# Dense layers' steps: the norm of h on ScalarE, other places for the pieces, and the residual's product kept in PSUM

**Trace summary.** One profiled execution on the slowest core, in us unless ns is written; L12 is line 12 of the kernel. 1 busy time (PEld: TensorE's weight loads), 2 busy tenths in 40 slices (PEclk: granted clock), 3 DMA queues, 4 the chain that ended last, 5 costly groups with the idle time before them and its releaser, 6 DMA issues.

```text
span 899.9 us, 27464 instructions
## 1 busy us (share of the span) xinstructions
PE 782.9 (87%) x8108; PEld 435.0 (48%) x8108; DVE 735.6 (82%) x1814; ACT 637.7 (71%) x1350; POOL 541.2 (60%) x817
## 2 busy tenths in 40 slices
PE   3578887888878788799999999999999999999985
PEld 1223343343434344355555555555555555565555
DVE  4678889889978789788888888888888888889643
ACT  1227777777767677687787787787787787787761
POOL 5564577677654234447567567567567567565545
PEclk7558999999999999999999999999999999999999
DMA  3654434533434345565666665766665665665120
GB/s 120 212 171 133 155 113 131 160 112 125 147 95 132 108 143 174 149 190 172 204 193 168 204 191 167 205 191 171 201 191 170 203 190 173 199 181 178 47 94 13
DMA packets 189804, 141.21 MB, mean 157 GB/s; under 512 B 9492, under 2 KB 178580, under 8 KB 189732
## 3 DMA queue, kind: packets, MB, share of 16 engines
q1 hardware_dynamic: 187460, 139.03, 51.6%
q10 hardware_dynamic: 2272, 1.31, 0.5%
HBM read 99.10 MB, written 40.42 MB: 155 GB/s over the span
## 4 chain that ended last, share of the span: by engine, by line
POOL 31%; issue 28%; PE 21%; DVE 14%; POOLq 2%; ACT 2%; DMA 0%; DVEq 0%; ACTq 0%; SPq 0%
DVE nmax L918 6%; PE ps_c L1033 5%; PE ps_t L1059 5%; POOL parts L577 4%; POOL rem L576 4%; PE ps_m L1154 2%; POOL z L639 2%; POOL resid L630 2%; POOL h2t L623 2%; POOL z L638 2%; PE ps_f L1171 2%; POOL rstd_r L568 2%; PE ps_s L1063 1%; POOL nb L620 1%; POOL hT L608 1%
## 5 line engine op out<-in xcount | busy, mean ns | idle before, releaser
L918 DVE TENSOR_REDUCE nmax<-ps_s 128x2 f32<-128x512 f32 x768 | 504.2, 681 | 80.8 <-PE ps_s L1063 75.7
L705 ACT ACTIVATE prob<-ps_t 128x512 f32<-128x512 f32 x768 | 432.2, 601 | 128.9 <-PE ps_t L1059 116.2
L1059 PE MATMUL ps_t<-qst,kst 64*128 64x256 bf16 x1536 | 268.8, 276 | 53.0 <-DVE nmax L918 45.2
L1063 PE MATMUL ps_s<-kst,qst 64*128 64x256 bf16 x1536 | 275.9, 282 | 6.7 <-DVE nmax L918 6.4
L1033 PE MATMUL ps_c<-prob,vx 128*32 128x256 f32 x3072 | 211.3, 393 | 0.0
L1059 PEld LDWEIGHTS ps_t<-qst,kst 64*128 64x128 bf16 x1536 | 98.3, 95 | 228.7 <-DVE nmax L918 112.7
L1033 PEld LDWEIGHTS ps_c<-prob,vx 128*32 128x32 f32 x3072 | 83.3, 110 | 68.5 <-issue 32.7
L1063 PEld LDWEIGHTS ps_s<-kst,qst 64*128 64x128 bf16 x1536 | 97.4, 95 | 21.8 <-DVE nmax L918 14.7
L576 POOL TENSOR_TENSOR rem<-qk,parts 128x512 f32<-128x512 f32 x46 | 53.5, 1164 | 63.7 <-ACT parts L760 63.7
L1171 PE MATMUL ps_f<-y1T,wp 128*128 128x256 f32 x256 | 69.7, 394 | 3.3 <-ACT hid L735 2.7
L561 POOL TENSOR_TENSOR veps_f<-mv_f,epsc 128x2 f32<-128x2 f32 x32 | 6.3, 197 | 100.7 <-DVE mv_f L805 100.7
(11 more groups left out here) (152 smaller groups left out, 1131.2 us busy)
## 6 DMA issues: line engine op xcount, KB each, us to landing
qst<-qk_s SPq DMA_DIRECT2D x48, 512.0 KB, 4.1
kst<-qk_s SPq DMA_DIRECT2D x48, 512.0 KB, 5.2
wp<-wp_d SPq DMA_DIRECT2D x32, 579.0 KB, 4.0
qk_s<-parts SPq DMA_DIRECT2D x96, 192.0 KB, 3.7
qk_s<-parts SPq DMA_DIRECT2D x96, 128.0 KB, 3.7
rows<-row_d SPq DMA_DIRECT2D x32, 384.0 KB, 4.8
wq<-wq_d SPq DMA_DIRECT2D x32, 193.0 KB, 2.4
qk_s<-parts SPq DMA_DIRECT2D x96, 64.0 KB, 3.6
```

Of the source, the lines that this page charges most:

```text
L705: a.activation(prob[:, c % 8], ps_t[c % 2][:], ACT.Exp, scale=SCALE).then_inc(s_exp, 1)
L918: ve.tensor_reduce(nmax[:, (m if c >= LAG else m + 1) % 2, :, j], ps_s[c % 2][:].rearrange("p (t k) -> p t k", t=NT), AX.X, ALU.max, negat ...
L1059: scored = te.matmul(ps_t[c % 2][:, t * S:(t + 1) * S], kst[m][rows_o, r, t * P:(t + 1) * P], qst[m][rows_o, r], start=True, stop=True)
L1063: last = te.matmul(ps_s[c % 2][:, t * S:(t + 1) * S], qst[i][rows_o, r, t * P:(t + 1) * P], kst[i][rows_o, r], start=True, stop=True)
```

**Timings so far.**

| what | value |
|---|---|
| time, median of 3 | 903.4 us (903.05 to 905.59) |
| the profiled execution: its own time | 902.19 us |
| span of that execution in the profile | 899.9 us |
| PE busy | 782.9 us (87%) |
| DVE (VectorE) busy | 735.6 us (82%) |
| ACT (ScalarE) busy | 637.7 us (71%) |
| POOL (GpSimd) busy | 541.2 us (60%) |
| maxima, DVE, 768 times | 504.2 us, 681 ns each |
| exp, ACT, 768 times | 432.2 us, 601 ns each |

**Computes.**

```python
h = _layernorm(x, axis=-1) * (1 + ca) + sa
x = x + ga * attn(h)          # attn: xn = layernorm(h) * gamma + beta; qkv; softmax; W_out; + h
h = _layernorm(x, axis=-1) * (1 + cb) + sb
x = x + gb * moe(h)           # 2 of 4 encoder layers for each sequence, weighted sum
```

**Modification.** In dense steps the norm of h (h to xn) goes from VectorE, (h - mean) * rstd, to ScalarE, h * rstd + nmr, with nmr = -mean * rstd now made by GpSimd for h too. The table SLOTS_A places many pieces elsewhere. GpSimd makes z1 and x before h2t instead of behind it. The residual's first product is written back to PSUM (pv) where it went to x2 in SBUF. The met waits ahead of the steps become 56 pairs on ScalarE (none before) and 24 on VectorE (36 before). On TensorE a branch "head" is added that is always False and so makes no instruction; idle_work takes its bank as an argument.

```diff
@@ -71,21 +71,21 @@
 
 
 SLOTS_A = {
-    "v": 0, "last quad": 1, "context back": 2, "max turn": 5, "context turn": 7, "h turn": 8, "q, k": 11,
-    "out": 13, "x turn": 14,
-
-    "x norm": 0, "context": 1, "max row": 4, "even lanes": 7, "odd lanes": 9, "h out": 7, "context out": 11, "q out": 11,
-    "k out": 12, "x out": 14,
-
-    "vx": 1, "divide": 3, "h sums": 4, "h norm": 6, "norm": 7, "x sums": 12, "residual": 13, "sums": 15,
+    "v": 0, "last quad": 1, "context back": 3, "max turn": 5, "context turn": 7, "h turn": 8, "q, k": 11,
+    "out": 12, "x turn": 15,
+
+    "x norm": 0, "context": 1, "max row": 5, "even lanes": 5, "odd lanes": 8, "context out": 9, "h out": 9,
+    "q out": 11, "k out": 11, "x out": 15,
+
+    "vx": 1, "h sums": 4, "divide": 5, "h norm": 6, "norm": 9, "x sums": 9, "residual": 13, "sums": 14,
     "sums join": 15, "token sums": 15,
 }
 SLOTS_F = {
     "last quad": 1, "v": 2, "context back": 2, "x turn": 4, "max turn": 6, "hidden 0": 6, "context turn": 7,
     "q, k": 10, "hidden 1": 10, "out": 15, "ffn 0": 15, "ffn 1": 15,
 
-    "context": 1, "x out": 4, "max row": 7, "context out": 7, "even lanes": 8, "odd lanes": 10, "relu 0": 9, "q out": 11,
-    "k out": 13, "relu 1": 13,
+    "context": 1, "x out": 4, "max row": 7, "context out": 7, "even lanes": 8, "relu 0": 9, "odd lanes": 10,
+    "q out": 11, "k out": 13, "relu 1": 13,
 
     "last residual": 0, "norm": 3, "vx": 5, "divide": 5, "last join": 6, "last norm": 9, "residual": 15,
     "sums join": 15,
@@ -97,7 +97,7 @@
 
     "x norm": 0, "h out": 1, "q out": 2, "k out": 2,
 
-    "h sums": 0, "vx": 1, "h norm": 2, "x sums": 2,
+    "h sums": 0, "vx": 1, "h norm": 0, "x sums": 2,
 }
 SLOTS_NEXT = {"x sums": 5}
 
@@ -275,7 +275,7 @@
         veps = {n: sb(f"veps_{n}", [P, NT]) for n in NORMS}
         rstd = {n: sb(f"rstd_{n}", [P, NT]) for n in NORMS}
         minus = sb("minus", [P, NT])
-        nmr = sb("nmr", [P, NT])
+        nmr = {n: sb(f"nmr_{n}", [P, NT]) for n in NORMS}
         epsc = sb("epsc", [P, NT])
         halfc = sb("halfc", [P, NT])
         xh = sb("xh", [P, NT, D])
@@ -559,11 +559,11 @@
                 def rsqrt(n, count):
                     pool.wait_ge(s_var[n], count)
                     ch.link(g.tensor_tensor(veps[n][:], mv[n][:, :, 1], epsc[:], ALU.add))
-                    if n == "x":
-
-                        ch.link(g.tensor_tensor(nmr[:], mv[n][:, :, 0], minus[:], ALU.mult))
+                    if n == "x" or n == "h":
+
+                        ch.link(g.tensor_tensor(nmr[n][:], mv[n][:, :, 0], minus[:], ALU.mult))
                         ch.link(g.tensor_tensor(rstd[n][:], veps[n][:], halfc[:], ALU.pow))
-                        g.tensor_tensor(nmr[:], nmr[:], rstd[n][:], ALU.mult).then_inc(s_rstd[n], 1)
+                        g.tensor_tensor(nmr[n][:], nmr[n][:], rstd[n][:], ALU.mult).then_inc(s_rstd[n], 1)
                     else:
                         g.tensor_tensor(rstd[n][:], veps[n][:], halfc[:], ALU.pow).then_inc(s_rstd[n], 1)
 
@@ -606,14 +606,6 @@
                     ge(pool, s_vp, p)
                     alone(pool)
                     g.tensor_copy(hT[:], h2T[:, bass.ds(f.pb, 1)].rearrange("p b s -> p (b s)")).then_inc(s_hTf, 1)
-                if f.ffn == 'a':
-
-                    pool.wait_ge(s_xh2, z + 1)
-                    ge(pool, s_xTe, z)
-                    alone(pool)
-                    ch.link(g.tensor_tensor(h2t[:], xh2[:], modrow(f.fb, CB), ALU.mult))
-                    alone(pool)
-                    g.tensor_tensor(h2t[:], h2t[:], modrow(f.fb, SB), ALU.add).then_inc(s_h2, 1)
                 if f.ffn == 'f':
                     v, r = z - UA, (m + 2) % RING
 
@@ -660,6 +652,14 @@
                     ch.link(g.tensor_tensor(z1[:], z1[:], modrow(f.pb, GA), ALU.mult))
                     alone(pool)
                     g.tensor_tensor(at(x, f.pb), z1[:], at(x, f.pb), ALU.add).then_inc(s_z, 1)
+                if f.ffn == 'a':
+
+                    pool.wait_ge(s_xh2, z + 1)
+                    ge(pool, s_xTe, z)
+                    alone(pool)
+                    ch.link(g.tensor_tensor(h2t[:], xh2[:], modrow(f.fb, CB), ALU.mult))
+                    alone(pool)
+                    g.tensor_tensor(h2t[:], h2t[:], modrow(f.fb, SB), ALU.add).then_inc(s_h2, 1)
                 if f.ahead == 'a':
                     rsqrt("x", p + 2)
                 if f.prep and f.static and u < 0:
@@ -684,6 +684,15 @@
                 act.dma_start(spare, fill[:, which].rearrange("p n -> p () n").broadcast_to([P, 2, CW])).then_inc(s_zero, 16)
             act.wait_ge(s_c, 32)
             a.activation(csig[:, 0], cT[:], ACT.Exp, scale=-1.0).then_inc(s_csig, 1)
+            for _ in range(56):
+                act.wait_ge(s_c, 32)
+                alone(act)
+
+            def normalise(n, count, src, out, done):
+                act.wait_ge(s_rstd[n], count)
+                for t in range(NT):
+                    last = a.activation(out[:, t], src[:, t], ACT.Identity, bias=nmr[n][:, t:t + 1], scale=rstd[n][:, t:t + 1])
+                last.then_inc(done, 1)
 
             def norm_x(f, b):
 
@@ -691,7 +700,7 @@
                 ge(act, s_h, b)
                 for t in range(NT):
                     src = x[:, b, t] if f.static else x[:, bass.ds(f.pb, 1), t].rearrange("p b d -> p (b d)")
-                    last = a.activation(xh[:, t], src, ACT.Identity, bias=nmr[:, t:t + 1], scale=rstd["x"][:, t:t + 1])
+                    last = a.activation(xh[:, t], src, ACT.Identity, bias=nmr["x"][:, t:t + 1], scale=rstd["x"][:, t:t + 1])
                 last.then_inc(s_xh, 1)
 
             def body(f):
@@ -705,6 +714,9 @@
                         a.activation(prob[:, c % 8], ps_t[c % 2][:], ACT.Exp, scale=SCALE).then_inc(s_exp, 1)
                     if f.due(f.prep, "x norm", c) and not (f.static and -4 < u < 1):
                         norm_x(f, p)
+                    if f.due(f.prep, "h norm", c):
+                        ge(act, s_tp, p)
+                        normalise("h", p + 1, h, xn, s_xn)
                     if f.due(f.maxrow, "max row", c):
                         act.wait_ge(s_mT, q + 1)
                         ge(act, s_mld, 32 * q)
@@ -787,7 +799,7 @@
             ch.link(ve.tensor_scalar(csig[:, 1], csig[:, 0], 1.0, None, ALU.add))
             ch.link(ve.reciprocal(csig[:, 2], csig[:, 1]))
             ve.tensor_tensor(csig[:, 1], cT[:], csig[:, 2], ALU.mult).then_inc(s_sil, 1)
-            for _ in range(36):
+            for _ in range(24):
                 dve.wait_ge(s_csig, 1)
                 alone(dve)
 
@@ -903,7 +915,7 @@
                     if f.post == 'a' and f.due(f.post, "residual", c):
                         dve.wait_ge(s_op, w + 1)
                         dve.wait_ge(s_z, w + 1)
-                        x2_done = ch.mark(ve.tensor_tensor(x2[:], pv, mod[:, bass.ds(f.wb, 1), GA, :].broadcast_to([P, NT, D]), ALU.mult))
+                        x2_done = ch.mark(ve.tensor_tensor(pv, pv, mod[:, bass.ds(f.wb, 1), GA, :].broadcast_to([P, NT, D]), ALU.mult))
                     if f.post == 'f' and f.due(f.post, "residual", c):
                         dve.wait_ge(s_op, w + 1)
                         dve.wait_ge(s_resid, w - UA + 1)
@@ -949,9 +961,6 @@
                             last_output(v, (m + 1) % RING)
                     if f.due(f.prep, "h sums", c):
                         join("h", h_sums)
-                    if f.due(f.prep, "h norm", c):
-                        ge(dve, s_tp, p)
-                        normalise("h", p + 1, h, xn, s_xn)
                     if f.due(f.post, "divide", c):
 
                         ch.after(rden_done)
@@ -966,7 +975,7 @@
                     if f.post == 'a' and f.due(f.post, "residual", c):
 
                         ch.after(x2_done)
-                        x_done = ch.mark(ve.tensor_tensor(at(x, f.wb), x2[:], at(x, f.wb), ALU.add))
+                        x_done = ch.mark(ve.tensor_tensor(at(x, f.wb), pv, at(x, f.wb), ALU.add))
                     if f.post == 'f' and f.due(f.post, "residual", c):
                         ch.after(x2_done)
                         r_sums = stats("r", x2)
@@ -1192,7 +1214,7 @@
 
 
 
-POOL_A, POOL_F = 40, 34
+POOL_A, POOL_F = 48, 34
 DVE_A, DVE_F = 28, 20
```

More of the change, by code:

```diff
@@ L1011, in _, with idle_work @@
             pe.wait_ge(s_const, 4)
-            def idle_work(n):
+            def idle_work(bank, n):
                 for _ in range(n):
-                    te.matmul(ps_s[0][:, 0:P], identb[:], identb[:], start=True, stop=True)
+                    te.matmul(bank[:, 0:P], identb[:], identb[:], start=True, stop=True)
             def half(head):
@@ L1073, in body @@
                 paired = f.scores == 'f'
-                end = f.static and u == U + 1
+                head = False
+                end = isinstance(u, int) and u == U + 1
+                if head:
+                    pe.wait_ge(s_xh, p + 1)
+                    idle_work(ps_f, 24)
```

(15 more changed lines are left out.)

**Effect.** Change in run time: -1.3%.

The kernel after takes 892.58 us (median of 4 runs, 890.31 to 894.13); the kernel before, beside it, 903.22 us. The medians are 10.6 us apart. The ratio on record is 0.9865, with a 95% interval from 0.9838 to 0.9891; of 904 us that is 12.2 us, with an interval of 9.9 to 14.6 us, and 10.6 lies within it. The profiled execution is the run of 894.13 us, the slowest of the four, so the spans of the two traces differ by 8.1 us only.

What follows compares the result with a forecast made beforehand. VectorE, with its hand-over of score banks to TensorE, was taken to set the dense steps' pace. Saving 0.71 us in each of twelve steps makes 8.5 us, 7 to 8 kept, all else counted as nothing: 896 us, range 889 to 902.5.

Steps and rivals of the forecast that it cites:

- That 0.71 us less on VectorE, twelve times, is kept almost whole, 7 to 8 us: Dense steps: the norm of h leaving VectorE saves 8.5 us over twelve steps, 7 to 8 kept, TensorE being the next bound.
- way to the slower side: Dense steps: TensorE waits for later xn, ScalarE's exp is held, costing 0.5 us a step net; about 908 us, chance 0.08.
- That the product in PSUM changes nothing: Residual in dense steps: keeping the first product in PSUM removes no instruction; the 425 ns stay.
- That the met waits are worth nothing: Start: VectorE's waits shrink by a third of 2.38 us, ScalarE's new 3.7 us fit 6.00 us of idling; counted as nothing.
- That the expert steps stay as they are: Expert steps: they run the same instructions, so zero was counted for them.
- That z1 ahead of h2t fills GpSimd's wait: Dense steps: z1 first fills GpSimd's 2.08 us wait for xh2, and the split of q and k starts with more slack.
- The start: Ahead of the steps: shorter waits on VectorE and new instructions on ScalarE, nothing counted for either.

**Why the prediction was right, and where it was wrong.**

The prediction was 896 us, between 889 and 902.5, and faster with a chance of 0.80. The kernel took 892.58 us: the direction and the range held; the gain was 10.6 us where 7.2 had been forecast. The sum behind it was not the right one, and that its total came near is in part luck: one term was far too large, and another that was put at nothing made up for it.

**The main cause.** The gain comes from the dense steps, and from the parts together: the new slots, GpSimd's order and the product in PSUM make room in which the norm on ScalarE costs less wait than it saves VectorE work. Without the norm, and with the met waits as before so that VectorE's program keeps its length, these parts took 898.0 us (ratio 0.9924); the norm with the changed met waits and none of them took 908.6 us (1.0041, slower than before); all together 0.9865. From the whole, taking back the slots alone led to 908.0 us, GpSimd's order alone to 912.4, the product in PSUM alone to 900.7. In the traces, nine dense steps took 144.74 us after and 152.40 before. Of these 7.66 us, 2.46 are a gap in VectorE's issue where the dense loop jumps back, gone after. About 2.2 are one step fewer at a lowered clock: three steps that are 1.89 us longer than the others before, two that are 1.75 us longer after. The 3.0 left are 0.33 us a step, half of the 0.67 us of work that left VectorE in each. This is a sum over one trace of each kernel, and the step count at a lowered clock need not repeat. Another 1.5 us come where the dense steps pass into the expert steps (18.0 us in place of 19.5), by the new places.

**That 0.71 us less on VectorE, twelve times, is kept almost whole, 7 to 8 us: this step failed.** Moving the norm with everything else in place gave 5.4 us (898.0 to 892.6), and some 2.6 of these are the gap at the dense jump, which went with VectorE's program length. VectorE was busy 15.3 of 16.9 us in a step, and it was read as the limit. It was one of two. TensorE needs xn for its transposes, and in the old places the longer way to xn (GpSimd's nmr, then two pieces on ScalarE) stopped TensorE for 0.91 us a step; VectorE then waited for scores, 18.1 us over nine steps against 5.1 before, and the kernel lost 3.7 us although the gap at the jump was gone. The prediction had this as its way to the slower side. It is what the norm does alone. The new places only soften it: there TensorE still waits 0.5 us a step for xn, and VectorE 9.5 us for scores over nine steps (0.7 us in most steps at the full clock, where before there is none), which fits the half of the relief that is lost.

**That the product in PSUM changes nothing: this step failed, too.** It counted instructions and took 425 ns each for granted. The product itself stayed at 431 ns. The sum that reads it has two inputs in SBUF when it is kept there. Its slot stayed, but GpSimd's work moved, and the sum now meets GpSimd's split of q and k: with the product in SBUF it took 1402 ns, with it in PSUM 416, and the kernel took 900.7 us in place of 892.6. In the old places the sum took 415 ns from SBUF: there it fell beside a small piece of GpSimd (128x2). The profile before did have a sign, on the other engine: this piece took 0.93 to 0.98 us where it began together with the sum, and 0.70 us where it began 0.3 to 0.4 us ahead. With that, it could have been asked what becomes of the sum once GpSimd's three parts of 1.16 us lie beside it. The Trainium skill's page "SBUF — State Buffer", section "Who interferes with whom", says that a VectorE instruction with two SBUF inputs contends with a GpSimd one that reads SBUF, that the port pair which they share is an exclusive lock, and that the order of issue decides who blocks. The trace agrees: begun 0.04 us behind GpSimd's piece, the sum took 1.40 us and ended 0.28 us after it, while with one input in PSUM, begun as close behind the same piece, it took 0.41 us.

**That the met waits are worth nothing: right for the time they take themselves, wrong for what hangs on them.** Their own price was as said: ScalarE still idled 5.22 us before its first norm, VectorE's gap shrank from 2.38 to 1.56 us. But with the met waits put back as they were, the kernel took 920.6 us, 28 us more, and with them alone changed the kernel before took 951.5 us, 47 us more than without. VectorE's expert loop then jumps back with a gap of 4.2 us, or of 3.2 and 4.1 us, and the step there takes 21.8 to 22.3 or 25.1 to 25.4 us in place of 17.1, five times. At the same time the packets of one instruction queue go from 34 to 64 or 89. The Trainium skill's page "Runtime: NRT & Kernel Launch", section "Instruction fetch mechanics", says that a taken branch whose target lies outside the part of the code that an engine holds has to wait for a fetch. The trace agrees, by the packets and by gaps that end in no other engine's work. Which address makes the difference was not measured, nor whether VectorE's 12 pairs alone do it: the 56 pairs on ScalarE were put in and taken out with them each time.

**That the expert steps stay as they are: right,** 458.2 us from the 21st unit's vx to the last before, 458.6 after, and only with the met waits changed as they were: with the norm moved and the waits left as before, each of five jumps in the expert steps cost about 5 us.

**That z1 ahead of h2t fills GpSimd's wait: right, and too small.** The wait went from 2.08 to 0.96 us. With the old order in the new slots it was 3.75 us, steps of 20.4 and 18.1 us came about, and 912.4 us: xh2 has moved from slot 7 to 9, so in the new slots the order was a condition, not an extra; in the old slots it gave nothing.

**The start: counted as nothing, it cost 0.8 us.** The first vx came at 27.76 us, before at 26.92. Most of it goes with the met waits: with them alone changed it came at 27.70. VectorE began earlier, but its modulation met GpSimd's products of h (0.92 us for a pair of pieces, 0.35 before). The norm's chain has two more pieces of 0.20 us; with the norm alone moved the first vx came at 27.20.

The errors went both ways. Within the whole the norm gave 5.4 us (with some 2.6 for the gap at the dense jump in it) where 7 to 8 had been counted, and the rest gave 6.9 us where nothing had been.

**What to carry to other kernels.**

When a busy engine is relieved, ask who waits for the moved result: here the same move lost 3.7 us in the old schedule and gave 5.4 in one that was shifted for it, each with 2.5 us from a gap at a jump that went with it. Before work of VectorE or of GpSimd is moved in time, look what the other does in the new place and how many inputs of VectorE's instruction lie in SBUF; an intermediate left in PSUM can save more than the instruction's own length. And where loops jump back, hold the program's length fixed in every comparison: read the gaps that end in "issue" at the jump and the packets of the instruction queues first, else an edit may be credited or blamed for where the loop happens to lie.

**What the runs showed of the hardware that was not expected.**

The same computation as in the kernel before, with 12 pairs of met wait and nop fewer on VectorE and 56 more on ScalarE, ran 5.3% longer (951.5 us), by gaps of 3 to 4 us at a loop's jump. The times of single jumps repeat: 25.36, 25.21, 25.38, 25.08 and 25.06 us for the five steps.

TensorE's clock fell in dense steps although TensorE was busy 14 of 16 us. Windows of the kernel after around one fall:

```profile
135.00:137.00 2.00, 1.16 (x10) 0.43 (x10) 2.00 (x5) 1.35 (x3) 1.68 (x4) 1.00 0.70 211
137.00:139.00 2.00, 1.70 (x18) 0.80 (x22) 1.66 (x5) 1.93 (x5) 1.45 (x2) 0.76 1.16 311
139.00:141.00 2.00, 2.00 (x21) 0.65 (x13) 0.95 (x5) 0.92 (x3) 1.12 (x2) 0.50 0.62 207
141.00:143.00 2.00, 2.00 (x12) 1.34 (x12) 1.21 (x3) 1.25 (x4) 1.57 (x5) 0.88 0.00 0
```

A stretch with TensorE busy 1.16 of 2.00 us comes first, then the lower of its two levels (0.50, 1.2 GHz) for about 3.4 us (shortfalls of 0.24, 0.50 and 0.12 in windows of 2 us, over 0.50), and VectorE waits 1.05 and 0.79 us for scores. Of the nine steps two have it in the kernel after; with the product in SBUF four are below 0.95. So some of the longer steps go with a lowered clock; whether the clock or the longer step comes first isn't shown. What decides between a step with the fall and one without it is left open.
